# Top-2 gates of a mixture-of-experts layer applied to the expert tiles' output rows on VectorE, with tanh values that travel with the rows

## The chip, the cores and the metric

The kernel runs on one core of a Trainium2 chip. The metric is the device time of one execution in microseconds. One execution was recorded by the hardware profiler; the rows below are of that one. In them PE is TensorE, DVE is VectorE, ACT is ScalarE, POOL is GpSimd and SP is SyncE, whose queue issues most of the DMAs.

## The reference, cut to what matters

`x` has 4 x 1024 tokens of width 128. A neighbour attention comes first, then a feed-forward layer with one shared expert and eight routed ones, of which each token uses two:

```python
x = x + attention(layernorm(x))
xf = layernorm(x)                                    # 4096 tokens
routing = softmax(xf @ router_w.T + router_b)        # over 8 experts
sel_w, sel_idx = top_k(routing, 2)
sel_w = sel_w / sel_w.sum(-1)                        # the two gates of a token
out = x + ffn_shared(xf) + sum(sel_w[k] * ffn_expert[sel_idx[k]](xf) for k in (0, 1))
# ffn(x) = gelu(x @ w1.T + b1) @ w2.T + b2, inner width 512
```

With l1 and l2 the two largest logits, the gates are 1/(1+exp(l2-l1)) and exp(l2-l1)/(1+exp(l2-l1)), which is 0.5 + 0.5 tanh((l1-l2)/2) and 0.5 - 0.5 tanh((l1-l2)/2).

## The kernel before, in words

All five engines run one instruction stream each, written out by hand in one order per engine, with semaphores between them; nothing is reordered by a scheduler, so an instruction that waits holds everything behind it on its engine.

**Front part, batches 0 to 3.** Attention, layer norm and routing go batch by batch (`choose`, L962 to L982, picks the two experts on VectorE; its last line, L982, keeps the logit gap in `gap`). The normalized rows lie in `rows[c % 2]`, each of `ROW` = 130 words: 128 values, at column D the row number that its output will have in `yg` (2 x token, L515), at column D+1 its first expert (L977). GpSimd then scatters each row twice into the HBM table `xg`, by expert (`scatter`, L521, 16 indirect DMAs for each batch), once the batch's `rows_ready` has seen the normalized rows and the positions (`routed`).

**Slot tiles.** The table is worked off in 23 tiles of 512 rows (`SLOT_TILES`), each of one expert. The five streams are `slot_pe`, `slot_act`, `slot_dve`, `put_tile` (GpSimd) and `load_tile` (SP), each with a step index i. In step i TensorE transposes the rows of tile i+1 (L1455), does the first layer of tile i (L1478 to L1480: a high and a low part make three matmuls for each of four chunks), transposes back the output of tile i-2 (L1461, `back`) and does the second layer of tile i-1 (L1493 to L1495). ScalarE evicts the transposed rows (L778), does the GELUs (L799, and again into `h_hi` for chunks 1 and 3, L801), evicts `back`'s result into `y_sb` (L783) and adds the output bias (L811, `yt`). VectorE works out the destination rows `y_rows` (L1206), the low part of the transposed rows (L1210), the high parts of chunks 0 and 2 (L1219) and the low parts of all four chunks (L1221). In the last step with a first layer (`last_up`) `back` stands ahead of the first layer. GpSimd copies four destination indices (L598), waits for `y_sb` and scatters its 4 x 128 rows into `yg` (L604), four DMAs a tile. SP loads the rows of tile i+3 (L430) and two halves of weights (L421).

**Shared expert and end.** The shared expert has eight tiles; six run ahead of the slot tiles, two (6 and 7) behind them (L1357 to L1376, L682 to L693, L1003 to L1011). Then:
- SP waits for all scatters (L469), loads `yg` back in eight pieces of 512 KB (L471), where each token has both of its rows, and stores eight pieces of the output (L475).
- ScalarE turns `gap` into exp (L831), VectorE makes `gate1` and `gate2` of it (L1233 to L1235).
- For each of the eight pieces ScalarE multiplies the second half by `gate1` (L838, four instructions), VectorE does x += first half x `gate2` (L1244, four instructions), GpSimd adds the scaled half (L615).

The order of steps on VectorE in the slot tiles is that of `slot_dve`:

```python
if runs(i, -1, tiles):  # tile i+1: y_rows (L1206), then xs_lo (L1210)
if runs(i, 0, tiles):   # tile i, chunks 0..3: wait gelu, wait down(i-1), h_hi (L1219; 0 and 2), h_lo (L1221)
```

Of the kernel before, what the change touches and what calls it, by code (L numbers as in the profile page):

```python
# [5 lines left out]
P = 128  # L6
# [22 lines left out]
ROW = D + 2  # L29
# [7 lines left out]
def preln_local_attention_moe(nc, x, attn_w, bo, sw1_t, sb1, sw2_t, sb2, rb,  # L37
# [12 lines left out]
    with ExitStack() as ctx:  # L50
# [41 lines left out]
        gate1 = sb("gate1", [P, TILES])  # L92
        gate2 = sb("gate2", [P, TILES])
# [103 lines left out]
        y_rows = sb("y_rows", [P, SJ * SLOT_TILES], int32)  # L197
        y_row = [sb(f"y_row{i}", [P, SJ], int32) for i in range(2)]
# [63 lines left out]
        gap_ready, gap_exp = sem("gap_ready"), sem("gap_exp")  # L262
# [5 lines left out]
        gates, scaled = sem("gates"), sem("scaled")  # L268
# [19 lines left out]
        class SlotPhase(Phase):  # L288

            def __init__(self, name):  # L290
# [6 lines left out]
                self.idx = sem(f"{name}_idx")  # L297
                self.row = sem(f"{name}_row")
# [84 lines left out]
        def _(sp):  # L383
# [41 lines left out]
            def load_rows(sp, k, par):  # L425

                wait(sp, ex.tin, k - 1)
                wait(sp, ex.idx, k - 1)
                row = sp.value_load(slot_row[0:1, bass.ds(k, 1)], min_val=0, max_val=PAD_ROW)
                sp.dma_start(xs[par], xg[bass.ds(row, SLOT), :].rearrange("(j p) c -> p j c", p=P))\  # L430
                    .then_inc(ex.rows_in[par], 16)
# [48 lines left out]
        def _(pool):  # L480
# [44 lines left out]
            def rows_ready(c):  # L525
                pool.wait_ge(norm2, 2 * (c + 1))
                pool.wait_ge(routed, c + 1)

# [82 lines left out]
            for n, g4 in enumerate(Y_ORDER):  # L611
                pool.wait_ge(scaled, n + 1)
                pool.wait_ge(second_in, n + 1)
                part = x_all[:, g4 * 4:(g4 + 1) * 4, :]
                g.tensor_tensor(part, y_back[g4][:, :, D:2 * D], part, ALU.add).then_inc(summed, 1)  # L615


        @block.scalar
        def _(act):
# [20 lines left out]
            def norm1_half(b, half):  # L640
# [7 lines left out]
                last.then_inc(norm1, 1)  # L648

# [105 lines left out]
            evacuate(3, range(0, 8))  # L755
# [8 lines left out]
            probs_high(3)  # L764
            shared_gelu(0)
            transposed2(2)
            shared_gelu(1, (0, 1))
# [3 lines left out]
            def slot_act(act, i, par, half):  # L771
# [7 lines left out]
                def back():  # L779
                    k = i - 2  # L780
                    act.wait_ge(ph.tout, k + 1)
                    wait(act, ph.y_out[par], (half - 1) * 16 * SJ)
                    a.activation(y_sb[par], bank[TOUT][:, :].rearrange("p (j d) -> p j d", j=SJ), ACT.Copy)\  # L783
                        .then_inc(ph.y, 1)

                last_up = isinstance(i, int) and i == tiles - 1
                if last_up:
                    back()
# [14 lines left out]
                if runs(i, 2, tiles) and not last_up:  # L803
                    back()
# [12 lines left out]
            for i in range(2, SH_BEFORE):  # L817
                shared_gelu(i)
                shared_out(i - 1)
# [9 lines left out]

            act.wait_ge(gap_ready, BATCHES)  # L830
            a.activation(gap[:, :], gap[:, :], ACT.Exp).then_inc(gap_exp, 1)  # L831

            act.wait_ge(gates, 1)
            for g in Y_ORDER:
                act.wait_ge(y_in[g], 16)
                for t in range(4):
                    first = y_back[g][:, t, D:2 * D]
                    last = a.activation(first, first, ACT.Copy, scale=gate1[:, g * 4 + t:g * 4 + t + 1])  # L838
                last.then_inc(scaled, 1)
# [3 lines left out]
        def _(dve):  # L843
# [118 lines left out]
            def choose(c):  # L962
# [19 lines left out]
                v.tensor_tensor(gap[:, c * TB:(c + 1) * TB], m2[:, :], m1[:, :], ALU.subtract).then_inc(gap_ready, 1)  # L982
# [216 lines left out]
            def slot_dve(dve, i, par, half):  # L1199

                ph, tiles = ex, SLOT_TILES
                if runs(i, -1, tiles):
# [5 lines left out]
                                           ALU.is_equal, ALU.add).then_inc(ph.idx, 1)  # L1208
                    dve.wait_ge(ph.xs_hi, k + 1)
                    v.tensor_tensor(xs_lo[kpar], bank[TIN][:, :], xs_hi[kpar].bitcast(fp32),  # L1210
                                    ALU.subtract).then_inc(ph.xs_lo, 1)
                if runs(i, 0, tiles):
# [335 lines left out]
```

## Time and profile before

| | us |
|---|---|
| median of 3 runs (lowest, highest) | 400.6 (400.38, 401.5) |
| the profiled execution | 402.82 |
| its span, first to last instruction | 401.1 |

| engine | busy in the span, us | instructions |
|---|---|---|
| PE | 318.2 (79%) | 1528 |
| DVE | 264.9 (66%) | 689 |
| ACT | 224.2 (56%) | 419 |
| POOL | 224.2 (56%) | 248 |

How to read it: shares over the whole span mix stages with different limits, so the stages are read one by one with a table of windows, then instruction by instruction in the timeline. "Idle before" names what ended an engine's wait. An engine's instructions overlap a little: the spacing of two starts is shorter than the duration shown.

### The profile page before, as it was taken

Reading aid. Unit: us, or ns where it says so; the run is one execution under the profiler, and the core shown is the slowest. Engines: PE = TensorE matmul, PEld = TensorE weight load, DVE = VectorE, ACT = ScalarE, POOL = GpSimd, SP = SyncE. Lnnn points to the kernel's source line nnn. Section 1 sums busy time; section 2 is a strip of 40 time slices with the busy share of each in tenths; the row PEclk is TensorE's granted clock in tenths of the full one; section 3 lists DMA queues with packets and bytes.
Section 4 is the critical chain, followed back from the end, with each engine's and each line's share of the span. In section 5 each row is a group of like instructions: output and inputs, shape, how many; then the busy total and the mean of one; then the engine's idle time right before and its main releaser. Section 6 shows DMA issues by size and latency. Waiting matters only on the chain.

```text
span 401.1 us, 6116 instructions
## 1 busy us (share of the span) xinstructions
PE 318.2 (79%) x1528; PEld 245.3 (61%) x1528; DVE 264.9 (66%) x689; ACT 224.2 (56%) x419; POOL 224.2 (56%) x248
## 2 busy tenths in 40 slices
PE   2488989894797586699789999999999998788100
PEld 2233667562685585587668888888888886566000
DVE  2934688967469759879466676666667667326790
ACT  1185747422404104278668787787878788545830
POOL 8435334408782766778500667666676667663350
PEclk9998999999579688989999999999999999889755
DMA  6827393606132111589657778786878774102941
GB/s 159 244 52 204 104 315 62 236 0 256 51 124 84 48 47 40 166 196 153 139 153 237 236 241 258 220 253 222 260 211 251 243 215 158 51 1 94 348 141 46
DMA packets 50792, 65.35 MB, mean 163 GB/s; under 512 B 5692, under 2 KB 38975, under 8 KB 50768
## 3 DMA queue, kind: packets, MB, share of 16 engines
q1 hardware_dynamic: 44480, 54.14, 46.8%
q0 software_dynamic: 5568, 10.58, 9.5%
q10 hardware_dynamic: 720, 0.36, 0.5%
q8 instruction: 9, 0.15, 0.2%
q14 instruction: 15, 0.12, 0.1%
HBM read 43.71 MB, written 23.17 MB: 167 GB/s over the span
## 4 chain that ended last, share of the span: by engine, by line
PE 46%; DVE 10%; ACT 5%; issue 3%; DVEq 0%; POOLq 0%; ACTq 0%
PE bank L1480 5%; PE bank L1478 5%; PE bank L1479 5%; PE bank L1495 5%; PE bank L1494 5%; PE bank L1493 5%; DVE x_all L1244 4%; PE bank L1461 3%; PE bank L1455 2%; PE bank L1306 1%; ACT h_hi L685 1%; PE bank L1369 1%; PE bank L1370 1%; PE bank L1371 1%; ACT h_sb L682 1%
## 5 line engine op out<-in xcount | busy, mean ns | idle before, releaser
L604 POOL DMA_INDIRECT expert_outputs<-y_sb,y_row x92 | 93.5, 1016 | 69.2 <-ACT y_sb L783 46.5
L521 POOL DMA_INDIRECT rows_by_expert<-rows,pos x64 | 66.9, 1045 | 29.3 <-issue 18.2
L799 ACT ACTIVATE h_sb<-bank,b_tile 128x512 f32<-128x512 f32 x92 | 62.0, 704 | 32.9 <-PE bank L1495 32.1
L1221 DVE TENSOR_TENSOR h_lo<-h_sb,h_hi 128x512 fp32r<-128x512 f32 x92 | 63.1, 692 | 22.2 <-ACT h_hi L801 20.6
L1478 PE MATMUL bank<-work 128*128 128x512 f32 x92 | 38.5, 418 | 0.0
L1493 PE MATMUL bank<-h_hi,work 128*128 128x512 f32 x92 | 38.3, 416 | 0.0
L1495 PE MATMUL bank<-h_hi,work 128*128 128x512 f32 x92 | 36.6, 398 | 0.0
L1480 PE MATMUL bank<-work 128*128 128x512 f32 x92 | 36.5, 397 | 0.0
L1494 PE MATMUL bank<-h_lo,work 128*128 128x512 f32 x92 | 36.5, 397 | 0.0
L1479 PE MATMUL bank<-work 128*128 128x512 f32 x92 | 36.4, 396 | 0.0
L682 ACT ACTIVATE h_sb<-bank,sb_sb 128x512 f32<-128x512 f32 x32 | 21.8, 694 | 24.2 <-PE bank L1359 21.4
L801 ACT ACTIVATE h_hi<-bank,b_tile 128x512 fp32r<-128x512 f32 x46 | 31.9, 693 | 0.0
L1275 PE MATMUL bank<-arena,wcomb 128*128 128x512 f32 x48 | 27.2, 689 | 4.9 <-ACT arena L711 4.4
L1306 PEld LDWEIGHTS bank<-attn_sb,arena 128*128 128x128 f32 x192 | 27.0, 224 | 3.7 <-DVE arena L906 3.3
L1306 PE MATMUL bank<-attn_sb,arena 128*128 128x128 f32 x192 | 27.5, 310 | 2.2 <-DVE xt_lo L956 1.4
L1219 DVE CAST h_hi<-h_sb 128x512 fp32r<-128x512 f32 x46 | 19.6, 426 | 13.6 <-PE bank L1495 13.6
L713 ACT ACTIVATE arena<-bank,bcomb 128x512 f32<-128x512 f32 x24 | 16.4, 686 | 19.6 <-PE bank L1275 19.5
L685 ACT ACTIVATE h_hi<-bank,sb_sb 128x512 fp32r<-128x512 f32 x28 | 19.4, 695 | 12.6 <-PE bank L1371 12.5
L906 DVE TENSOR_TENSOR arena<-bank,arena 128x384 f32<-128x384 f32 x32 | 16.5, 550 | 13.1 <-issue 8.3
L1210 DVE TENSOR_TENSOR work<-bank,work 128x512 fp32r<-128x512 f32 x23 | 15.9, 692 | 13.9 <-ACT work L778 13.9
L1286 PE MATMUL bank<-arena,score_mask 128*128 128x384 f32 x64 | 21.7, 488 | 2.0 <-DVE arena L895 2.0
L1005 DVE TENSOR_TENSOR h_lo<-h_sb,h_hi 128x512 fp32r<-128x512 f32 x32 | 21.1, 689 | 2.9 <-ACT h_hi L685 2.3
(186 smaller groups left out, 718.3 us busy)
## 6 DMA issues: line engine op xcount, KB each, us to landing
work<-expert_weights SPq DMA_DIRECT2D x46, 512.0 KB
expert_weights<-work SPq DMA_DIRECT2D x16, 512.0 KB, 3.4
xs<-rows_by_expert SPq DMA_DIRECT2D x23, 260.0 KB, 4.1
arena<-expert_outputs SPq DMA_DIRECT2D x6, 512.0 KB, 6.4
h_sb<-ew_t SPq DMA_DIRECT2D x10, 256.0 KB, 4.3
rows_by_expert<-pad_rows SPq DMA_DIRECT2D x9, 260.0 KB
x_all<-x SPq DMA_DIRECT2D x4, 512.0 KB, 5.5
x_all<-bo POOLq DMA_DIRECT2D x4, 512.0 KB, 6.3
```

The lines of the kernel that those rows point to most:

```text
L521: g.indirect_dma_start(xg[:, :], bass.IndirectOffsetOnAxis(ap=pos[:, c * TB + t:c * TB + t + 1], axis=0), rows[c % 2][:, t, :], None).then ...
L604: g.indirect_dma_start(yg[:, :], bass.IndirectOffsetOnAxis(ap=y_row[par][:, j:j + 1], axis=0), y_sb[par][:, j, :], None, bounds_check=last ...
L799: last = a.activation(h_sb[:, c, :], bank[UP[c]][:, :], ACT.Gelu_apprx_tanh, bias=bias)
L801: last = a.activation(h_hi[:, c, :], bank[UP[c]][:, :], ACT.Gelu_apprx_tanh, bias=bias)
L1221: v.tensor_tensor(h_lo[:, c, :], h_sb[:, c, :], h_hi[:, c, :].bitcast(fp32), ALU.subtract).then_inc(ph.h_lo, 1)
L1306: last = m.matmul(bank[5 + half][:, t * D:(t + 1) * D], weighted[half][:, n, t * P:(t + 1) * P], wo_sb, start=(n == 0), stop=(n == NEIGH - 1))
L1478: m.matmul(to, w_hi, hi, start=True, stop=False)
L1479: m.matmul(to, w_hi, lo, start=False, stop=False)
L1480: m.matmul(to, w_lo, hi, start=False, stop=True).then_inc(ph.up, 1)
L1493: m.matmul(bank[DOWN][:, :], w_hi, h_hi[:, c, :], start=(c == 0), stop=False)
L1494: m.matmul(bank[DOWN][:, :], w_hi, h_lo[:, c, :], start=False, stop=False)
L1495: m.matmul(bank[DOWN][:, :], w_lo, h_hi[:, c, :], start=False, stop=(c == FC - 1))\
```

## The change

The gate is applied to each tile's output rows before they are scattered, so that at the end the two rows of a token are only added. Every row carries the tanh value in a 131st word.

- `ROW` becomes D + 3. For each batch ScalarE writes tanh(0.5 gap) into column D+2 of `rows` (`gate`), and `scatter` waits for it (`gates`). `gap` is now m1 - m2. `gate(0)` stands in the middle of `evacuate(3)`, `gate(1)` ahead of `shared_gelu(0)`, `gate(2)` behind `transposed2(2)`, `gate(3)` behind `shared_gelu(2)`.
- In each slot step VectorE makes `side` (+0.5 or -0.5) and `y_gate` = side x tanh, and evicts `back`'s result itself with the gate in one instruction (`gated`), ahead of chunk 3's work. ScalarE's `back` is removed.
- SP's load of a tile's rows also waits for `y_gate`, the last reader of the buffer.
- At the end the exponential, the gates' arithmetic, ScalarE's and GpSimd's passes go; VectorE adds both halves, two instructions for each piece.

```diff
-ROW = D + 2
+ROW = D + 3
@@ load_rows (SP)
                 wait(sp, ex.idx, k - 1)
+                wait(sp, ex.gate, k - 1)
@@ rows_ready (GpSimd)
                 pool.wait_ge(routed, c + 1)
+                pool.wait_ge(gates, c + 1)
@@ end (GpSimd)
-            for n, g4 in enumerate(Y_ORDER):
-                pool.wait_ge(scaled, n + 1)
-                pool.wait_ge(second_in, n + 1)
-                part = x_all[:, g4 * 4:(g4 + 1) * 4, :]
-                g.tensor_tensor(part, y_back[g4][:, :, D:2 * D], part, ALU.add).then_inc(summed, 1)
@@ ScalarE
+            def gate(c):
+                act.wait_ge(gap_ready, c + 1)
+                if c >= 2:
+                    act.wait_ge(scattered[c - 2], 16 * 2 * TB)
+                a.activation(rows[c % 2][:, :, D + 2], gap[:, c * TB:(c + 1) * TB], ACT.Tanh, scale=0.5)\
+                    .then_inc(gates, 1)
...
-            evacuate(3, range(0, 8))
+            evacuate(3, range(0, 6))
+            gate(0)
+            evacuate(3, range(6, 8))
...
             probs_high(3)
+            gate(1)
             shared_gelu(0)
             transposed2(2)
+            gate(2)
             shared_gelu(1, (0, 1))
...
-                def back():
-                    k = i - 2
-                    act.wait_ge(ph.tout, k + 1)
-                    wait(act, ph.y_out[par], (half - 1) * 16 * SJ)
-                    a.activation(y_sb[par], bank[TOUT][:, :].rearrange("p (j d) -> p j d", j=SJ), ACT.Copy)\
-                        .then_inc(ph.y, 1)
...
                 shared_gelu(i)
+                if i == 2:
+                    gate(BATCHES - 1)
                 shared_out(i - 1)
...
-            act.wait_ge(gap_ready, BATCHES)
-            a.activation(gap[:, :], gap[:, :], ACT.Exp).then_inc(gap_exp, 1)
-
-            act.wait_ge(gates, 1)
-            for g in Y_ORDER:
-                act.wait_ge(y_in[g], 16)
-                for t in range(4):
-                    first = y_back[g][:, t, D:2 * D]
-                    last = a.activation(first, first, ACT.Copy, scale=gate1[:, g * 4 + t:g * 4 + t + 1])
-                last.then_inc(scaled, 1)
@@ slot_dve (VectorE), behind y_rows of tile k = i + 1
+                    wait(dve, ph.gate, k)
+                    v.tensor_scalar(side[:, :], xs[kpar][:, :, D + 1], slot_expert[:, bass.ds(k, 1)], -0.5,
+                                    ALU.is_equal, ALU.add).then_inc(ph.side, 1)
+                    dve.wait_ge(ph.side, k + 1)
+                    v.tensor_tensor(y_gate[:, bass.ds(k * SJ, SJ)], side[:, :], xs[kpar][:, :, D + 2],
+                                    ALU.mult).then_inc(ph.gate, 1)
...
+                def gated():
+                    k = i - 2
+                    dve.wait_ge(ph.tout, k + 1)
+                    dve.wait_ge(ph.gate, k + 1)
+                    wait(dve, ph.y_out[par], (half - 1) * 16 * SJ)
+                    v.scalar_tensor_tensor(y_sb[par], y_gate[:, bass.ds(k * SJ, SJ)].unsqueeze(2).to_broadcast([P, SJ, D]),
+                                           0.5, bank[TOUT][:, :].rearrange("p (j d) -> p j d", j=SJ),
+                                           ALU.add, ALU.mult).then_inc(ph.y, 1)
+
+                last_up = isinstance(i, int) and i == tiles - 1
+                if last_up:
+                    gated()
                 if runs(i, 0, tiles):
                     for c in range(FC):
+                        if c == FC - 1 and runs(i, 2, tiles) and not last_up:
+                            gated()
...
+                elif runs(i, 2, tiles):
+                    gated()
@@ end (VectorE)
-            dve.wait_ge(gap_exp, 1)
-            link(v.tensor_scalar(gate2[:, :], gap[:, :], 1.0, None, ALU.add))
-            link(v.reciprocal(gate1[:, :], gate2[:, :]))
-            v.tensor_tensor(gate2[:, :], gate1[:, :], gap[:, :], ALU.mult).then_inc(gates, 1)
             dve.wait_ge(sh.y, SH_TILES)
-            dve.wait_ge(gates, 1)
-            for g in Y_ORDER:
+            for n, g in enumerate(Y_ORDER):
                 dve.wait_ge(y_in[g], 16)
-                for t in range(4):
-                    tile = g * 4 + t
-                    ins = v.scalar_tensor_tensor(x_all[:, tile, :], y_back[g][:, t, 0:D], gate2[:, tile:tile + 1],
-                                                 x_all[:, tile, :], ALU.mult, ALU.add)
-                ins.then_inc(second_in, 1)
+                part = x_all[:, g * 4:(g + 1) * 4, :]
+                v.tensor_tensor(part, y_back[g][:, :, 0:D], part, ALU.add).then_inc(second_in, 1)
+                dve.wait_ge(second_in, n + 1)
+                v.tensor_tensor(part, y_back[g][:, :, D:2 * D], part, ALU.add).then_inc(summed, 1)
```

## Rows read from the trace of the kernel before

**Rows 1.** Windows: length, busy PE, PEld, DVE, ACT, POOL; PE clock, DMA share, GB/s

```profile
220.00:330.00 110.00, 110.00 (x552) 89.80 (x550) 74.20 (x137) 88.04 (x155) 74.47 (x86) 1.00 0.79 239
330.00:360.00 30.00, 23.97 (x101) 19.05 (x100) 12.15 (x22) 17.30 (x30) 20.18 (x25) 0.89 0.24 72
...
342.00:344.50 2.50, 2.50 (x8) 2.18 (x9) 0.00 (x0) 0.72 (x2) 1.94 (x2) 0.50 0.12 35
```

**Rows 2.** Timeline of one steady slot tile: start us, us, instruction, idle before

```profile
282.61 1.37 DVE L1221 TENSOR_TENSOR h_lo<-h_sb,h_hi 128x512 fp32r<-128x512 f32 x2
283.90 0.22 DVE L1206 SCALAR_TENSOR_TENSOR y_rows<-xs,slot_expert 128x4 f32 x1
284.76 0.69 DVE L1210 TENSOR_TENSOR work<-bank,work 128x512 fp32r<-128x512 f32 x1 [0.64 <-ACT work L778]
285.81 0.43 DVE L1219 CAST h_hi<-h_sb 128x512 fp32r<-128x512 f32 x1 [0.37 <-PE bank L1495]
287.92 0.69 DVE L1221 TENSOR_TENSOR h_lo<-h_sb,h_hi 128x512 fp32r<-128x512 f32 x1 [0.95 <-ACT h_hi L801]
```

**Rows 3.** Timeline of the first slot steps

```profile
203.63 0.22 DVE L1206 SCALAR_TENSOR_TENSOR y_rows<-xs,slot_expert 128x4 int32<-128x4 f32 x1
203.76 0.68 DVE L1210 TENSOR_TENSOR work<-bank,work 128x512 fp32r<-128x512 f32 x1
204.59 0.63 PE L1455 MATMUL bank<-ident,xs 128*128 128x128 f32 x4 [1.61 <-DVE work L1210]
```

**Rows 4.** Timeline of the last slot steps

```profile
340.19 1.36 DVE L1221 TENSOR_TENSOR h_lo<-h_sb,h_hi 128x512 fp32r<-128x512 f32 x2
340.70 0.62 ACT L783 ACTIVATE y_sb<-bank 128x512 f32<-128x512 f32 x1
341.95 1.11 PE L1461 MATMUL bank<-ident,yt 128*128 128x128 f32 x4 [2.86 <-ACT yt L811]
351.81 1.12 PE L1461 MATMUL bank<-ident,yt 128*128 128x128 f32 x4 [2.39 <-ACT yt L811]
354.35 0.97 POOL L604 DMA_INDIRECT expert_outputs<-y_sb,y_row  x1 [1.40 <-ACT y_sb L783]
```

**Rows 5.** Timeline of the end

```profile
368.22 0.66 PE L1376 MATMUL bank<-ident,yt 128*128 128x128 f32 x4 [1.73 <-ACT yt L693]
372.35 1.28 ACT L831 ACT_TABLE_LOAD   x1
373.08 0.69 DVE L1011 TENSOR_TENSOR x_all<-bank,x_all 128x512 f32<-128x512 f32 x1 [3.48 <-PE bank L1376]
373.65 0.23 ACT L831 ACTIVATE gap<-gap 128x32 f32<-128x32 f32 x1
388.59 1.26 POOL L615 TENSOR_TENSOR x_all<-arena,x_all 128x512 f32<-128x512 f32 x1 [0.82 <-DVE x_all L1244]
390.67 1.26 POOL L615 TENSOR_TENSOR x_all<-arena,x_all 128x512 f32<-128x512 f32 x1 [0.82 <-DVE x_all L1244]
```

**Rows 6.** One line's instructions, ns min/median/max: L1244 on VectorE

```profile
L1244 DVE SCALAR_TENSOR_TENSOR x_all<-arena,gate,x_all x24: 337/341/1399, 374.8 to 390.2; 128x128 f32<-128x128 f32 x24
```

**Rows 7.** Landing of L475 (stores), then windows as in rows 1

```profile
DMA to landing us min/median/max: 2.3/2.3/4.1
...
368.50:371.00 2.50, 2.50 (x15) 2.10 (x13) 0.69 (x1) 0.00 (x0) 0.00 (x0) 1.00 1.01 349
393.00:394.00 1.00, 0.00 (x0) 0.00 (x0) 0.00 (x0) 0.00 (x0) 0.00 (x0) 0.50 0.82 229
```

**Rows 8.** Timeline around the gate of batch 3

```profile
173.57 1.18 POOL L521 DMA_INDIRECT rows_by_expert<-rows,pos  x1 [0.28 <-POOL rows L515]
175.16 0.70 ACT L693 ACTIVATE yt<-bank,sb_sb 128x512 f32<-128x512 f32 x1
177.09 0.60 PE L1376 MATMUL bank<-ident,yt 128*128 128x128 f32 x4
215.25 0.39 SPq L430 DMA_DIRECT2D xs<-rows_by_expert  x1
```

More of the change, by code:

```diff
@@ L91, in preln_local_attention_moe @@
         xt_lo = sb("xt_lo", [P, TOKENS], fp32r)
-        gate1 = sb("gate1", [P, TILES])
-        gate2 = sb("gate2", [P, TILES])
         pos1 = sb("pos1", [P, TILES], int32)
@@ L197, in preln_local_attention_moe @@
         y_rows = sb("y_rows", [P, SJ * SLOT_TILES], int32)
+        side = sb("side", [P, SJ])
+        y_gate = sb("y_gate", [P, SJ * SLOT_TILES])
         y_row = [sb(f"y_row{i}", [P, SJ], int32) for i in range(2)]
@@ L261, in preln_local_attention_moe @@
         ranks = sem("ranks")
-        gap_ready, gap_exp = sem("gap_ready"), sem("gap_exp")
+        gap_ready, gates = sem("gap_ready"), sem("gates")
         routed = sem("routed")
@@ L267, in preln_local_attention_moe @@
         biases = sem("biases")
-        gates, scaled = sem("gates"), sem("scaled")
         pad_out = sem("pad_out")
@@ L297, in __init__ @@
                 self.idx = sem(f"{name}_idx")
+                self.side = sem(f"{name}_side")
+                self.gate = sem(f"{name}_gate")
                 self.row = sem(f"{name}_row")
@@ L778, in slot_act @@
                     a.activation(xs_hi[1 - par], bank[TIN][:, :], ACT.Copy).then_inc(ph.xs_hi, 1)
-                def back():
-                    k = i - 2
-                    act.wait_ge(ph.tout, k + 1)
-                    wait(act, ph.y_out[par], (half - 1) * 16 * SJ)
-                    a.activation(y_sb[par], bank[TOUT][:, :].rearrange("p (j d) -> p j d", j=SJ), ACT.Copy)\
-                        .then_inc(ph.y, 1)
-                last_up = isinstance(i, int) and i == tiles - 1
-                if last_up:
-                    back()
                 if runs(i, 0, tiles):
@@ L802, in slot_act @@
                         last.then_inc(ph.gelu, 1)
-                if runs(i, 2, tiles) and not last_up:
-                    back()
                 if runs(i, 1, tiles):
@@ L981, in choose @@
                 v.tensor_tensor(either[:, :, :], sel1[:, :, :], sel2[:, :, :], ALU.add).then_inc(chosen, 1)
-                v.tensor_tensor(gap[:, c * TB:(c + 1) * TB], m2[:, :], m1[:, :], ALU.subtract).then_inc(gap_ready, 1)
+                v.tensor_tensor(gap[:, c * TB:(c + 1) * TB], m1[:, :], m2[:, :], ALU.subtract).then_inc(gap_ready, 1)
             def place(c):
```

## The prediction

> **What bounds the kernel now.** I read the windows by stage first. From 220 to 330 us, the steady slot tiles, TensorE is busy 110.00 of 110 us at the full granted clock, VectorE 74.20 and ScalarE 88.04 [rows 1]. There only TensorE's work counts, and anything that the other two gain or lose is hidden while no wait on TensorE comes of it. From 330 to 360 us TensorE is busy 23.97 of 30 us: the slot tiles run out and it waits for other engines. Then I read the timelines of four places: a steady tile, the first slot steps, the last ones, and the end. A tile is 32 TensorE instructions (24 of the two layers, 8 transposes), so the 552 are 17.25 tiles of 6.38 us each, and VectorE is busy 4.30 us of a tile [rows 1]. In a steady tile it waits three times: 0.64 us for ScalarE's xs_hi, 0.37 us for TensorE's second layer, 0.95 us for h_hi of chunk 1 [rows 2]. In the first steps TensorE itself waits 1.61 us for VectorE's L1210 [rows 3]. In the last ones it waits 2.86 and 2.39 us for ScalarE's yt [rows 4]. At the end nothing is left for TensorE: the last shared rows are added at 373.08, a table load, an exp and three small VectorE instructions stand before the first gated piece, and the last GpSimd addition starts at 390.67 and ends at 391.93 [rows 5].
>
> **The end.** Pieces leave every 390.67 - 388.59 = 2.08 us [rows 5]. The shape of that: a GpSimd addition of 1.26 us, then 0.82 us idle for VectorE. A gating instruction of VectorE takes 0.34 us, but up to 1.40 us [rows 6]: the one that runs beside a GpSimd addition is stretched by about its length, so the two engines take turns. The Trainium skill's GPSIMD Engine Reference (1. Specifications) says that GpSimd's SBUF interfaces are shared with VectorE, whose instructions with two SBUF inputs contend; by that rule, the trace agrees.
>
> After the change VectorE is alone. Its first addition can start behind L1011, at 373.08 + 0.69 = 373.77. A 128x512 addition costs 0.69 us (L1221 with two SBUF inputs, L1011 with one from PSUM [rows 2, 5]); the second of a piece waits for the first, the overlap of neighbours and that wait about cancel, so a piece costs 1.38 us and eight 11.0 us: the last ends at 384.8, against 391.93. **-7.1 us.**
>
> Next late are the DMAs. 4.19 MB come back and 2.10 MB go out, 6.29 MB. They move 349 GB/s from 368.5 on [rows 7], so all take 18.0 us, to 386.5, if the queues never run dry. The last store lands 2.3 us after its issue when alone, 4.1 at most, behind loads [rows 7]: 387.1 to 388.9. I take 2.9 us, nearer the lone one since the loads are over by then (4.19 MB at 349 GB/s is 12.0 us, 380.5, and the last piece is needed at 383.4). **+0.6 us given back**, bounds 0 and 1.8. What stands behind the last store (to 401.1) is fixed.
>
> **The steady tile.** VectorE gets `gated`, `side` and `y_gate`. The trace has no scalar_tensor_tensor from PSUM with a broadcast input; below it is bounded by 0.69 us (L1210 reads PSUM in that shape), above by 1.40 us (the worst L1244). I take 0.69, the nearer shape. The small ones are like L1206, 0.22 us each [rows 2]. Added: 0.69 + 0.44 = 1.13 us, at most 1.84. `gated`'s own input is made by L1461 right behind the first layer, before the gelu of chunk 3 exists, so it fills a place where VectorE is only working off its queue. The three waits are 1.96 us together; 4.30 + 1.13 = 5.43 us of 6.38. So the time for TensorE is **0**, for both bounds. Without that cover every microsecond costs 21 tiles' worth. ScalarE loses L783, 0.62 us a tile, and is not the bound: 0. GpSimd's scatter waits for y_sb some tenths longer; it is busy 74.47 of 110 us [rows 1] and catches up, and SP's row load, two tiles ahead, waits 0.4 us more for y_gate; behind it in SP's queue stands only the half of the weights that waits for TensorE's next second layer anyway: 0. Rows are 524 bytes, not 520: 0.8% more bytes in the xs loads and scatters, hidden.
>
> **The first steps.** Between L1206 and L1210 of tile 1 come `side` and, behind a wait for it, `y_gate`. L1210 follows L1206 after 0.13 us now [rows 3]; after the change it follows after 0.13 + 0.22 + 0.04 + 0.13 = 0.52 us (0.04 us estimated for a wait on one's own result). TensorE waits for this, so **+0.4 us**; bounds 0.1 (two small spacings hidden) and 1.65: a TensorE wait of 1.73 us left the clock alone [rows 5], one of 2.39 us was followed by the lower level [rows 4], and this one grows from 1.61 to 2.0. That level costs half of 2.5 us, 1.25 us [rows 1].
>
> **The last steps.** L1461 at 341.95 waits for yt, which stands behind y_sb on ScalarE. Without y_sb it could start 0.48 us earlier, but it also needs the output bank, now freed by `gated` on VectorE: the first L1221 of the pair at 340.19 is over at 340.86 (1.36 - 0.69), `gated` ends at 341.55, TensorE starts at 341.6. **-0.35 us.** The wait is then still 2.5 us, above the 2.39 that lowered the clock to 1.2 GHz, so I expect no gain from that; 0 and -1.25 are the bounds. What follows moves along, GpSimd's last scatters too: they wait for y_sb of tile 21 at 354.35 [rows 4].
>
> **The gates.** A tanh on 128x8 costs ScalarE at most 0.23 us, as the exp [rows 5]. `gate(0)`, `gate(1)` and `gate(2)` stand where ScalarE next waits for TensorE's results in the stream; were none of them hidden they would cost 0.7 us. `gate(3)` stands before yt at 175.16: +0.2 us, hidden, since TensorE takes up yt's result only at 177.09 [rows 8]. It comes 1.9 us after the first scatter of batch 3 was issued (173.57), so those 16 scatters end 1.9 us later; their first reader is the row load at 215.25 [rows 8]. At 1.5 us each, an estimate from its 1.18 us busy and 0.28 us idle, they end near 199, 16 us ahead of it: 0.
>
> Whether tanh and the kernel's gelu live in one table no row shows. ScalarE: Activation LUTs of the Trainium skill (Table sets: the hidden batching unit) lists tanh beside exp, and for gelu only says that the tanh-approximated one is separate; by that page each gate behind the gelu's load could switch tables twice. I take none and carry it as a rival.
>
> **Sum.** -7.1 + 0.6 + 0.4 - 0.35 = -6.45, say -6.4 us. The profiled execution, 402.82, becomes 396.4; it lies 2.2 above the median of the runs, 400.6, which becomes **394.2**.
>
> **Rivals.**
> - A, forecast (0.70): the end gives 6.5, the loop hides all. 392.3 to 396.
> - B, VectorE's added work shows in some tiles (0.13): a wait of 0.1 us on TensorE in each of 21 tiles, 2.1 us: 396.3. Against it: 1 us of VectorE's waits is left.
> - C, table switches (0.05): a load is 1.28 us [rows 5]. Two and the tanh at `gate(3)` put yt at 175.16 off by 2.8 us, TensorE by some 1.5 (it takes up yt's result at 177.09 [rows 8], which would come at 178.7): 395.7. Against: ScalarE's copies, identities and gelus of the slot tiles run with no load between them, so a table holds several functions. The page named speaks for it.
> - D, slower (0.07): VectorE becomes the bound of the loop. It decides when the added work passes 6.38 - 4.30 = 2.08 us a tile. If `gated` costs 1.40 us [rows 6] and one of the small instructions with two SBUF inputs waits out a GpSimd DMA instruction of 0.97 us [rows 4], the sum is 1.40 + 0.44 + 0.97 = 2.81, 0.73 over, x 21 = 15.3 us: 400.6 - 6.4 + 15.3 = 409.5. For: the stretched L1244 shows that VectorE can be held by GpSimd, which is busy through the loop [rows 1]. Against: there L1221, with two SBUF inputs, keeps 0.69 us beside those DMA instructions [rows 2].
> - E, the stores drain at the rate of a lone one, 229 GB/s [rows 7] (0.05): the 2.10 MB take 9.2 us from 380.5, to 389.7, 2.0 us more than in A: 396.2.
>
> A measurement of this kernel tells about 0.3% (1.2 us) from no change. Faster: A, B, C, E nearly whole, 0.89; within: 0.04, between B and D; slower 0.07. The range, 392.3 to 397.3, takes in the kept clock (-1.25 and some), both bounds of the stores, the lowered clock of the first steps, and B, C and E; it leaves out D.
>
> **What would show it.** Right: TensorE still busy 110 of 110 in the steady stretch; one L1210 and one new evict of about 0.69 us per tile; two additions of 0.69 us per piece, pieces every 1.4 us; no table load behind the gelu's; last store some 6.5 us earlier against the last L1011. Wrong: new waits of TensorE on `work` (L1210) or `h_lo` in the loop; `gated` over 1 us; pieces that wait for y loads.

## The result, and the profile after

The gated kernel takes 388.19 us (median of 4 runs, 387.94 to 389.0) against 401.05 us (4 runs, 400.38 to 402.26): a ratio of 0.9676, 95% interval 0.9643 to 0.9709. The forecast, 394.2 us with a range from 392.3 to 397.3, had the sign right and the size wrong: twice the gain came, and it lies below the range. The profiled execution took 389.0 us, span 387.2; the one of before 402.82, span 401.1.

First the windows of the kernel after, in the stretches of [rows 1] and the last stores' (columns as there):

```profile
220.00:330.00 110.00, 110.00 (x552) 90.60 (x551) 87.33 (x191) 79.71 (x138) 74.11 (x86) 1.00 0.78 239
330.00:360.00 30.00, 24.29 (x110) 19.17 (x108) 17.03 (x32) 15.62 (x27) 21.38 (x25) 0.94 0.25 73
342.00:344.50 2.50, 2.50 (x14) 2.13 (x15) 1.10 (x2) 0.69 (x1) 1.60 (x2) 1.00 0.34 132
380.00:386.00 6.00, 0.00 (x0) 0.00 (x0) 3.12 (x5) 0.00 (x0) 0.00 (x0) 0.50 1.15 346
```

The steady stretch is what it was for TensorE, 552 instructions in 110 us, while VectorE went from 74.20 to 87.33 us and ScalarE from 88.04 to 79.71. New is the clock in the third row: 1.00 where [rows 1] has 0.50; over the whole of 330 to 360 us it is 0.94 against 0.89, since one stretch at the lower level is left of two.

A steady tile on VectorE (timeline, the counterpart of [rows 2]):

```profile
276.42 0.69 DVE L1228 TENSOR_TENSOR h_lo<-h_sb,h_hi 128x512 fp32r<-128x512 f32 x1
277.03 0.68 DVE L1210 SCALAR_TENSOR_TENSOR y_sb<-y_gate,bank 128x512 f32<-128x512 f32 x1
277.63 0.68 DVE L1228 TENSOR_TENSOR h_lo<-h_sb,h_hi 128x512 fp32r<-128x512 f32 x1
278.23 0.22 DVE L1193 SCALAR_TENSOR_TENSOR y_rows<-xs,slot_expert 128x4 f32 x1
278.37 0.22 DVE L1197 TENSOR_SCALAR side<-xs,slot_expert 128x4 f32<-128x4 f32 x1
278.71 0.17 DVE L1200 TENSOR_TENSOR y_gate<-side,xs 128x4 f32 x1
278.79 0.68 DVE L1203 TENSOR_TENSOR work<-bank,work 128x512 fp32r<-128x512 f32 x1
```

`gated` is one instruction of 0.68 us, `side` and `y_gate` 0.22 and 0.17. L1203 doesn't wait for xs_hi here, where [rows 2] has 0.64 us of such a wait.

TensorE's waits in the first and the last slot steps and for the last shared tile (timeline; the first two answer to [rows 3] and [rows 4]):

```profile
204.92 0.63 PE L1456 MATMUL bank<-ident,xs 128*128 128x128 f32 x4 [1.95 <-DVE work L1203]
341.96 0.63 PE L1462 MATMUL bank<-ident,yt 128*128 128x128 f32 x4 [2.54 <-DVE y_sb L1210]
350.44 0.66 PE L1462 MATMUL bank<-ident,yt 128*128 128x128 f32 x4 [2.39 <-ACT yt L807]
371.06 0.65 PE L1377 MATMUL bank<-ident,yt 128*128 128x128 f32 x4 [0.78 <-ACT yt L697]
```

The end (timeline; the counterpart of [rows 5]), then the landing of the stores, L477, as in [rows 7]:

```profile
371.76 0.69 DVE L998 TENSOR_TENSOR x_all<-bank,x_all 128x512 f32<-128x512 f32 x1 [3.52 <-PE bank L1377]
372.48 0.69 DVE L1245 TENSOR_TENSOR x_all<-arena,x_all 128x512 f32<-128x512 f32 x1
373.21 0.69 DVE L1247 TENSOR_TENSOR x_all<-arena,x_all 128x512 f32<-128x512 f32 x1
373.82 0.68 DVE L1245 TENSOR_TENSOR x_all<-arena,x_all 128x512 f32<-128x512 f32 x1
...
382.50 0.69 DVE L1247 TENSOR_TENSOR x_all<-arena,x_all 128x512 f32<-128x512 f32 x1
```

```profile
DMA to landing us min/median/max: 3.6/5.4/7.3
```

VectorE alone starts a piece every 1.34 us (372.48 to 373.82), and the last ends at 383.19. Nothing of this explains 13.9 us of span. What does is the closing code, the instructions at the end of each engine's stream, all put under L50 by the trace. A DRAIN is one of them; it ends some time after the last instruction ahead of it on its engine, and its length counts from when it is taken up, so only its end tells something. The view of that line gives each instruction's length in ns and its start. Before:

```profile
L50 DVEq DRAIN  x1: 6272/6272/6272, 384.3 to 384.3; - x1
L50 POOLq DRAIN  x1: 10202/10202/10202, 390.6 to 390.6; - x1
L50 SPq COMPARE_BRANCH  x1: 38/38/38, 394.3 to 394.3; - x1
L50 SPq EVENT_SEMAPHORE  x1: 17/17/17, 401.0 to 401.0; - x1
```

And after, with GpSimd's last instruction from the timeline:

```profile
L50 POOLq DRAIN  x1: 12678/12678/12678, 362.3 to 362.3; - x1
L50 DVEq DRAIN  x1: 730/730/730, 382.5 to 382.5; - x1
L50 SPq COMPARE_BRANCH  x1: 38/38/38, 386.9 to 386.9; - x1
L50 SPq EVENT_SEMAPHORE  x1: 17/17/17, 387.2 to 387.2; - x1
```

```profile
365.06 1.00 POOL L607 DMA_INDIRECT expert_outputs<-y_sb,y_row  x1 [0.31 <-issue]
```

SyncE's COMPARE_BRANCH comes when its wait for the last store is over. Before, the stores were there at 394.3, and the core still ran to 401.1; the one thing that is still running is on GpSimd: its DRAIN ends at 390.6 + 10.2 = 400.8, that is 8.9 us behind its last addition, which ends at 391.93 [rows 5]. After, it ends at 362.3 + 12.7 = 375.0, again 8.9 us behind the last instruction (366.06), but now that is under VectorE's pieces. The span ends 0.3 us behind the stores.

So the 13.9 us, cut where both traces have the same event:

| stretch | before | after | difference |
|---|---|---|---|
| to the end of TensorE's wait in the first steps | 204.59 | 204.92 | +0.33 |
| from there to the start of L1461/L1462 in the last steps | 137.36 | 137.04 | -0.32 |
| from there to the transposes of the last shared tile | 30.44 | 29.10 | -1.34 |
| from there until the last store is there | 21.9 | 15.8 | -6.1 |
| from there to the end of the span | 6.8 | 0.3 | -6.5 |

The first row is no clean effect of the change: the wait itself grew by 0.34 us, and what stands ahead of it varies by up to 4 us between profiled executions (below); that it cancels here is chance. The third row is mostly the granted clock, by the third row of the windows above.

The last shared tile's transposes start at 371.06 above, and before at:

```profile
372.39 0.66 PE L1376 MATMUL bank<-ident,yt 128*128 128x128 f32 x4 [0.78 <-ACT yt L693]
```

### The profile page after: what moved, and what is told of

It reads as the page before. It is cut to its first block, busy times and chain, and to the rows that moved or that the text cites. A ratio compares the mean times of both kernels' runs of the same rounds, so it can differ in the third digit from the quotient of the medians.

```text
span 387.2 us, 6138 instructions
## 1 busy us (share of the span) xinstructions
PE 316.7 (82%) x1528; PEld 244.8 (63%) x1528; DVE 277.0 (72%) x739; ACT 202.2 (52%) x366; POOL 213.5 (55%) x240
## 4 chain that ended last, share of the span: by engine, by line
PE 44%; DVE 10%; DMA 3%; issue 3%; SPq 2%; ACT 2%; ACTq 0%; DVEq 0%
PE bank L1481 6%; PE bank L1479 5%; PE bank L1496 5%; PE bank L1480 5%; PE bank L1494 5%; PE bank L1495 5%; DMA xs<-rows_by_expert 3%; PE bank L1462 3%; PE bank L1456 3%; DVE x_all L1247 1%; PE bank L1307 1%; DVE x_all L1245 1%; SPq L449 1%; SPq L450 1%; DVE rows L935 1%
## 5 line engine op out<-in xcount | busy, mean ns | idle before, releaser
L607 POOL DMA_INDIRECT expert_outputs<-y_sb,y_row x92 | 94.7, 1030 | 67.9 <-DVE y_sb L1210 44.4
L523 POOL DMA_INDIRECT rows_by_expert<-rows,pos x64 | 65.7, 1027 | 31.8 <-issue 18.2
L1494 PE MATMUL bank<-h_hi,work 128*128 128x512 f32 x92 | 38.7, 420 | 0.0
L1496 PE MATMUL bank<-h_hi,work 128*128 128x512 f32 x92 | 37.0, 402 | 0.0
L717 ACT ACTIVATE arena<-bank,bcomb 128x512 f32<-128x512 f32 x24 | 16.4, 686 | 19.5 <-PE bank L1276 19.4
L689 ACT ACTIVATE h_hi<-bank,sb_sb 128x512 fp32r<-128x512 f32 x28 | 19.5, 695 | 12.3 <-PE bank L1372 12.2
L1226 DVE CAST h_hi<-h_sb 128x512 fp32r<-128x512 f32 x46 | 19.7, 429 | 5.9 <-PE bank L1496 4.8
L499 POOL TENSOR_TENSOR work<-yt,work 128x512 fp32r<-128x512 f32 x6 | 7.5, 1268 | 25.9 <-ACT work L665 25.9
```

Of the source, the lines that this page charges most:

```text
L523: g.indirect_dma_start(xg[:, :], bass.IndirectOffsetOnAxis(ap=pos[:, c * TB + t:c * TB + t + 1], axis=0), rows[c % 2][:, t, :], None).then ...
L607: g.indirect_dma_start(yg[:, :], bass.IndirectOffsetOnAxis(ap=y_row[par][:, j:j + 1], axis=0), y_sb[par][:, j, :], None, bounds_check=last ...
L1494: m.matmul(bank[DOWN][:, :], w_hi, h_hi[:, c, :], start=(c == 0), stop=False)
L1496: m.matmul(bank[DOWN][:, :], w_lo, h_hi[:, c, :], start=False, stop=(c == FC - 1))\
```

## The experiments

Differences of a microsecond or two are read from such stretches, not from medians: kernels that are the same up to the first slot steps come there between 200.91 and 204.92 us in their profiled executions, and the medians carry that. Each of the three groups of runs below has its own runs of the kernel before beside it (medians 402.51, 401.6 and 400.47), but none has the gated kernel again, so a comparison of a later median with its 388.19 us is good to some 1.5 us, the distance of the medians of before.

**Is GpSimd's closing DRAIN the missing half?** Theory D says that it ends some 9 us behind GpSimd's last instruction, whatever that is; rival R that only real work of GpSimd's does this, or that the end hangs on something else. The gated kernel gets a memset of one column on GpSimd that waits for the eighth sum:

```diff
+            pool.wait_ge(summed, 8)
+            g.memset(half_neg[:, 0:1], -0.5)
```

> The changed kernel, and one more GpSimd instruction, a memset of one column, behind the last sum. Theory D: GpSimd's closing DRAIN ends about 8.9 us after GpSimd's last instruction (391.93 to 400.8 before, 366.1 to 375.0 after), and it, not the stores, ended the kernel before. Then the memset at 383.3 moves the end from 387.2 to about 392.3: +5.1 us, 393.3 us. Rival R: what stood behind the last store before belongs to GpSimd's eight large additions or to the stores, and a tiny instruction costs nothing: 388.2 us, unchanged.

Measured: 392.98 us (4 runs, 392.11 to 393.8), ratio 0.9754 (0.9726 to 0.9782). The memset, then the view of L50:

```profile
382.74 0.10 POOL L613 MEMSET half_neg<- 128x1 f32 x1 [17.19 <-DVE x_all L1249]
```

```profile
L50 POOLq DRAIN  x1: 9015/9015/9015, 382.7 to 382.7; - x1
L50 SPq COMPARE_BRANCH  x1: 38/38/38, 386.4 to 386.4; - x1
```

The stores are there at 386.4 and the DRAIN ends at 391.7. From the transposes of the last shared tile to the end of the span it is 21.5 us (370.54 to 392.0) against 16.1 in the gated kernel: an instruction of 0.10 us costs 5.3 us there. The medians are 4.8 us apart. D holds.

The same memset behind the fifth sum (`summed, 5`), so that the DRAIN ends near the stores:

> The same with the memset behind the fifth of the eight sums, at about 379.2. Theory D: DRAIN ends at 388.2, 1 us behind the end of the changed kernel: +1.0 us, 389.2 us, and in the profile the DRAIN ends 8.9 us after the memset. Rival R: unchanged, 388.2 us.

Measured: 387.88 us (4 runs, 386.16 to 389.78), ratio 0.9646 (0.9599 to 0.9693). By time alone this settles nothing, since the two expectations are 1 us apart and the runs spread over 3.6. In its trace the memset is at 375.65, the DRAIN takes 9.0 us again, and the span ends at 384.9, 0.3 us behind it and 1.8 us behind the COMPARE_BRANCH (383.1). Against `late_pool8`, of the same group and different only in which sum the memset waits for, the median is 5.1 us lower.

**The same on the kernel before.** GpSimd's eight additions go to VectorE, and everything else stays, the gating instructions of the end too:

```diff
-                g.tensor_tensor(part, y_back[g4][:, :, D:2 * D], part, ALU.add).then_inc(summed, 1)
...
+                dve.wait_ge(second_in, n + 1)
+                dve.wait_ge(scaled, n + 1)
+                v.tensor_tensor(part, y_back[g][:, :, D:2 * D], part, ALU.add).then_inc(summed, 1)
```

> The kernel before, with only GpSimd's eight additions moved to VectorE, behind its own gating instructions of the same piece. Theory D: a piece costs VectorE 4 x 0.27 + 0.69 + 0.04 = 1.8 us, the last of eight ends at 374.8 + 14.4 = 389.2 instead of 391.93, the last store lands at 391.5, and nothing stands behind it since GpSimd ended at 365.5: span 392, 9 us shorter, 392 us. Rival R (6.8 us stand behind the last store whatever GpSimd does): span 398.3, 398 us.

Measured: 392.74 us (4 runs, 390.91 to 394.31), ratio 0.9768 (0.974 to 0.9795). Its last pieces on VectorE:

```profile
382.80 1.13 DVE L1239 SCALAR_TENSOR_TENSOR x_all<-arena,gate,x_all 128x128 f32<-128x128 f32 x4
383.97 0.69 DVE L1245 TENSOR_TENSOR x_all<-arena,x_all 128x512 f32<-128x512 f32 x1
384.58 1.13 DVE L1239 SCALAR_TENSOR_TENSOR x_all<-arena,gate,x_all 128x128 f32<-128x128 f32 x4
```

Four gating instructions take 1.13 us together, none is stretched any more (the longest of the 32 is 0.35 us, against 1.40 before), and a piece takes 1.78 us instead of 2.08. So the stretch goes with GpSimd's addition, as it does if the two take turns, and one engine does the work of both in less time.

Then the same with a memset of GpSimd's behind the last sum:

```diff
+            pool.wait_ge(summed, 8)
+            g.memset(half_neg[:, 0:1], -0.5)
```

> The one before, with a memset of one column on GpSimd behind the last sum. Theory D: DRAIN ends at 389.3 + 8.9 = 398.2, so 6.2 us more than without the memset: 398 us. Rival R: the same time as without it.

Measured: 398.62 us (4 runs, 398.3 to 398.83), ratio 0.9899 (0.9879 to 0.9919): 5.9 us given back by an instruction that does next to nothing. COMPARE_BRANCH is at 389.9, the end of the span at 396.9. By the stretches behind the last shared tile's transposes (372.39 before, 369.75 in `before_dve_adds`) moving the additions gives 9.3 us: the stores are there after 19.1 us instead of 21.9, which is 2.9 for the shorter pieces, and 0.4 us instead of 6.8 stand behind them, which is 6.4 for the DRAIN.

**How much room has VectorE in the loop?** `gated`'s instruction is done once or three times more ahead of the real one, into spare tiles:

```diff
+                    for n in range(1):
+                        v.scalar_tensor_tensor(y_spare[n][:, :, :], y_gate[:, bass.ds(k * SJ, SJ)].unsqueeze(2).to_broadcast([P, SJ, D]),
+                                               0.5, bank[TOUT][:, :].rearrange("p (j d) -> p j d", j=SJ),
+                                               ALU.add, ALU.mult)
```

> The gated kernel with gated's instruction done once more ahead of it, into a spare tile (0.68 us more of VectorE per slot tile). Theory L (the loop has room, since only TensorE's work counts there): TensorE stays busy 110.0 of 110 us from 220 to 330, VectorE goes from 87.3 to about 99 of 110, and only the last steps show it, where y_sb stands before the transposes: up to +0.7 us twice, 388.2 to 389.6 us. Theory V (VectorE's work shows in each tile): 0.68 us x 21 tiles, 402 us.

Measured: 393.88 us (6 runs, 390.48 to 395.28), ratio 0.9821 (0.9768 to 0.9874), 1.45% of before more than the gated kernel: 5.8 us. Theory L missed. The windows from 220 to 330, and the place where the loss arises:

```profile
220.00:330.00 110.00, 108.65 (x531) 86.26 (x530) 92.11 (x197) 76.55 (x132) 68.60 (x83) 1.00 0.77 232
```

```profile
278.20 0.68 DVE L1215 SCALAR_TENSOR_TENSOR y_sb<-y_gate,bank 128x512 f32<-128x512 f32 x1
278.94 0.42 PEld L1467 LDWEIGHTS bank<-ident,yt 128*128 128x128 f32 x4 [0.36 <-DVE y_sb L1215]
```

The program makes the output transposes wait for y_sb, since `gated` reads the bank that they write. The profile names this wait only in some tiles, but in all 19 tiles from 212 to 340 us the transposes' first weight load starts 0.05 to 0.12 us behind the end of y_sb, so nothing is left between the two. In the gated kernel y_sb is over at 277.03 + 0.68 = 277.71 and the same load starts at:

```profile
278.05 0.14 PEld L1462 LDWEIGHTS bank<-ident,yt 128*128 128x128 f32 x1
```

That is 0.34 us later, and 0.12 to 0.44 over its tiles, most of them from 0.22 to 0.34. So the room is 0.1 to 0.3 us. From the first steps to the last, without the wait at their end, the gated kernel takes 137.04 - 2.54 = 134.50 us, this one 141.93 - 3.16 = 138.77: 0.2 us a tile. The other 0.6 us of the longer wait and 1.6 us of the lower clock behind it come on top. TensorE's busy share (108.65 of 110) shows little of the loss; the number of its instructions, 531 against 552, shows it.

> The gated kernel with gated's instruction done three times more (2.04 us more of VectorE per slot tile, 5.10 + 2.04 = 7.14 of a tile of 6.42). Theory L: now VectorE is the bound; each steady tile grows by at least 0.7 us, TensorE waits for h_lo or work, 388.2 + 21 x 0.7 = 403, and with its other waits kept (0.94 us a tile) up to 423. Had VectorE's load nothing to do with the loop's time: 388 to 390.

Measured: 417.05 us (4 runs, 414.75 to 417.5), ratio 1.0389 (1.0327 to 1.0452). That is within Theory L's 403 to 423, but not by the waits that it named: TensorE is busy 92.29 of 110 us and waits for y_sb, not for h_lo or work, in every tile (some 1.2 to 1.5 us); a tile takes 7.8 us (waits end at 345.38, 353.20, 360.94). VectorE shows 95.30 us busy of 110 and still waits 0.84 us a tile for ScalarE's h_hi. So even here it is not its sum that binds, but the round: y_sb, TensorE's transposes and what stands behind them up to the next first layer, ScalarE's h_hi, VectorE's work up to the next y_sb. The two runs agree on its length. The spare instructions start 0.60 us (one) and 1.79 us (three) ahead of y_sb; a tile takes 6.63 us (110 us, 531 instructions, 32 a tile) and 7.80 us (451). Without them the round is 6.03 and 6.01 us, against TensorE's 6.38.

**Does the place of `gated` count?** It goes behind chunk 3, the one edit:

```diff
-                        if c == FC - 1 and runs(i, 2, tiles) and not last_up:
-                            gated()
...
-                elif runs(i, 2, tiles):
+                if runs(i, 2, tiles) and not last_up:
                     gated()
```

> The gated kernel with gated placed behind VectorE's work on chunk 3 of each slot tile, instead of ahead of it. Theory: in the last steps TensorE's wait for y_sb (2.54 us at 341.96) grows by the one h_lo (0.69 us) or so to about 3.2 us, +0.7 us in all; in the steady loop the second layer's result is taken later, and TensorE still is busy all the time: 388.9. Rival: the place of gated inside a tile counts nowhere, 388.2, or it costs in each tile, +0.2 us x 21, 392.

Measured: 394.66 us (4 runs, 392.31 to 397.39), ratio 0.986 (0.9787 to 0.9933). The rival's second half holds (it costs in each tile), and more: nothing is added on VectorE, and yet 0.26 us a tile is lost (143.22 - 3.23 = 139.99 against 134.50), by the same wait:

```profile
279.72 0.42 PEld L1460 LDWEIGHTS bank<-ident,yt 128*128 128x128 f32 x4 [0.44 <-DVE y_sb L1210]
```

The wait in the last steps grew from 2.54 to 3.23 us, as the theory had it.

**The eviction back on ScalarE**, in its old place and without a gate (this leaves the gating of the rows out; `side` and `y_gate` stay):

```diff
+                    a.activation(y_sb[par], bank[TOUT][:, :].rearrange("p (j d) -> p j d", j=SJ), ACT.Copy)\
+                        .then_inc(ph.y, 1)
...
-                    v.scalar_tensor_tensor(y_sb[par], y_gate[:, bass.ds(k * SJ, SJ)].unsqueeze(2).to_broadcast([P, SJ, D]),
-                                           0.5, bank[TOUT][:, :].rearrange("p (j d) -> p j d", j=SJ),
-                                           ALU.add, ALU.mult).then_inc(ph.y, 1)
```

> The gated kernel with the eviction of the output rows back on ScalarE, where the kernel before has it, without a gate (it leaves the gating out; side and y_gate stay). Forecast's terms: steady loop 0, last steps +0.35 us (y_sb stands before yt on ScalarE again), so 388.5. Rival: moving it off ScalarE gave more, since TensorE's transposes wait for yt there three times: 389.5 to 390.

Measured: 385.69 us (6 runs, 384.42 to 391.43), ratio 0.9635 (0.9578 to 0.9692). Neither expectation has that median. Its profiled execution comes to the first steps at 200.91, 4.0 us before the gated kernel's, and from there to the end of the span takes 182.5 us against 182.3; the wait in the last steps is 2.87 against 2.54 us. So by stretches the forecast's terms stand (no loss in the loop, last steps +0.33). The interval overlaps the gated kernel's, 0.9643 to 0.9709, so the lower median shows no gain; in the profiled execution the difference lies ahead of the slot tiles.

**xs_lo ahead of the small instructions** on VectorE (the lines come ahead of y_rows and go behind y_gate):

```diff
+                    dve.wait_ge(ph.xs_hi, k + 1)
+                    v.tensor_tensor(xs_lo[kpar], bank[TIN][:, :], xs_hi[kpar].bitcast(fp32),
+                                    ALU.subtract).then_inc(ph.xs_lo, 1)
```

> The gated kernel with xs_lo (L1203) placed ahead of y_rows, side and y_gate on VectorE. If the three small instructions ahead of it are on the path in the first slot step (TensorE waits 1.95 us for L1203 at 204.92), that wait shortens by 0.3 to 0.6 us and the kernel takes 387.7; in the steady loop xs_lo then waits for xs_hi again (0.6 us a tile) and nothing changes. Rival: this wait holds back other instructions behind it on VectorE, so the time is the same or longer, 388.2 to 389.

Measured: 387.44 us (6 runs, 384.3 to 388.81), ratio 0.9661 (0.961 to 0.9711), not to be told from the gated kernel. The wait in the first steps is 1.47 instead of 1.95 us, and behind it everything takes as long (182.2 us). The term is shown at its place.

**What holds the end now?** Two edits and both with the last one. `direct`: the scatters of the last three tiles take their row numbers from y_rows, without GpSimd's copy ahead of each.

```diff
+                    direct = isinstance(k, int) and k >= SLOT_TILES - 3
+                    if direct:
+                        rows_at = y_rows[:, k * SJ:(k + 1) * SJ]
...
-                            yg[:, :], bass.IndirectOffsetOnAxis(ap=y_row[par][:, j:j + 1], axis=0),
+                            yg[:, :], bass.IndirectOffsetOnAxis(ap=rows_at[:, j:j + 1], axis=0),
```

> The gated kernel, whose last three tiles' scatters take their row numbers from y_rows directly instead of from a copy that GpSimd makes ahead of each. GpSimd's last scatters and the loads of y behind them come up to 3 us earlier (loads now issued from 367.2). The pieces still start behind the last shared addition, so VectorE's chain ends as before, 15.8 us behind the start of the last transposes; if the stores are held up by the loads' backlog, the last lands up to 1 us earlier: 387.2. If VectorE's chain alone sets the end: 388.2.

`early_pieces`: three pieces are added while the last shared tile is computed; its own addition stands behind them.

```diff
-        Y_ORDER = list(range(2, Y_GROUPS)) + [0, 1]
+        Y_ORDER = [2, 3, 4, 5, 0, 1, 6, 7]
...
+                if n == EARLY_PIECES:
+                    shared_add(SH_BEFORE + 1)
```

> The gated kernel with three pieces of the sum added while the last shared tile is still computed, and the order of the pieces changed to fit. If the loads of y, which start at 367.2, hold them back, this gives under 1 us (387.4); if they came in time, VectorE's chain would end 3 x 1.33 = 4 us earlier (384.2), up to what the transfers let through.

`best`: both, and xs_lo first.

> The gated kernel with direct, early_pieces and xs_lo first together. Loads of y up to 3 us earlier, three pieces in VectorE's waits for the last shared tile, 0.5 us of the first slot step: the end is then set by the transfers. 3 us gained by the loads, 0.5 by the first step: 384.7 to 385.5. GpSimd's last scatter then ends near 362, its closing DRAIN near 371, far ahead of the stores, so that no part of it shows. Rival, that the stores wait for the bandwidth of the loads however early the pieces come: 386 to 387.

Measured, with the time from the last shared tile's transposes to the end of the span, which is 16.1 us in the gated kernel:

| | median, us | ratio, interval | last transposes to end |
|---|---|---|---|
| direct | 387.23 (383.32 to 388.93) | 0.9663 (0.9602 to 0.9724) | 14.9 |
| early_pieces | 387.59 (384.89 to 390.86) | 0.97 (0.9647 to 0.9754) | 16.0 |
| best | 386.56 (383.09 to 387.49) | 0.9639 (0.9584 to 0.9693) | 14.0 |

In `direct` VectorE's chain starts and runs as before, and the end still comes 1.3 us earlier: its stores land in 2.3/3.7/5.6 us (minimum, median, maximum) against 3.6/5.4/7.3, because the loads are out of their way (issued from 361.7, 5.8 us ahead of the last transposes; 3.9 in the gated kernel). In `early_pieces` the first piece waits 2.87 us for its load, and little is left of the three pieces' start: VectorE is done 11.5 us behind the last transposes instead of 12.1, and the stores are there no earlier. From the issue of the first load until the last store is there it is 19.7 us in the gated kernel, 19.6 in `early_pieces` and 19.4 in `best`; only in `direct` it is 20.3, where the last store lands 2.3 us after its issue and VectorE's chain sets the end. So the transfers set the end of the gated kernel, 1.3 us beyond what VectorE's chain and a lone store would give. In `best` VectorE is done 4.1 us before the COMPARE_BRANCH (379.6 and 383.7), and the DMA share is 1.15 until then:

```profile
380.00:383.00 3.00, 0.00 (x0) 0.00 (x0) 0.00 (x0) 0.00 (x0) 0.00 (x0) 0.50 1.15 345
```

`best` gains 2.1 us at the end and 0.5 us in the first steps by its trace, less than the 3.5 that I expected; its median lies in the rival's 386 to 387, and its stores do wait for the transfers. Its clock fell behind the wait in the last steps, which hides 1.6 us of the gain. Its interval overlaps the gated kernel's, so that it is the faster of the two is shown by the stretches, not by the ratio.

## Why the prediction was wrong

**The step that failed** is one sentence: "What stands behind the last store (to 401.1) is fixed." It was 6.8 us, the largest term of the end after the pieces, and I put it down as constant without a row for it. 6.5 of it was GpSimd's closing DRAIN, running from GpSimd's last instruction, and the change takes GpSimd's last instruction away by 25.9 us. The forecast less this, 394.2 - 6.5 = 387.7, is 0.5 us from the median, which is in part luck: of the 13.9 us by the traces I had 6.4, and the rest is 6.5 for the DRAIN, 1.3 for the clock in the last steps and 0.3 for the pieces, less 0.7 for the stores. `late_pool8` and `before_dve_adds_late_pool` show the DRAIN from both sides: one memset puts 5.3 and 6.6 us more between the stores and the end of the span.

Point by point:
- The end, -7.1: the last piece ends 19.5 us behind the last transposes before (391.93 - 372.39), 12.1 after (383.19 - 371.06): -7.4. A piece is 1.34 us, not 1.38. That the two engines had taken turns holds (`before_dve_adds`).
- Given back by the stores, +0.6, bounds 0 and 1.8: the last store lands 3.6 us after its issue, against the 2.3 of the lone one: +1.3. I had the last store alone, since the loads are over by then. But the stores begin at 374.15, with loads issued up to 374.1 that take up to 8.1 us to land, and the backlog stays: the DMA share is 1.15 up to 386 us at 346 GB/s, not the 229 of a lone store. `direct`, with earlier loads, brought the last store back to 2.3 us. Right in kind, mis-sized by 0.7.
- The steady tile, 0: right for the change as it is (134.50 us between the first and the last steps, in both), and wrong in its bounds. I said that up to 1.84 us of added work would cost nothing, since VectorE's waits are 1.96 us together. With 1.13 + 0.68 = 1.81 us (`gated_plus1`) it cost 0.2 us a tile. The sum of waits was the wrong measure: what counts is how long y_sb is over before TensorE wants its bank, 0.1 to 0.3 us, or by the length of the round 0.35. Rival D's point of decision, 2.08 us, was therefore too high for work ahead of y_sb, and its mechanism another: when y_sb is over, not VectorE's load. That the change itself fitted in was right, but with much less to spare than I wrote.
- The durations: `gated` 0.68 us (0.69 taken), `side` 0.22, `y_gate` 0.17.
- The first steps, +0.4: the wait grew from 1.61 to 1.95, +0.34, and the clock stayed. The bound with a lower clock is real: in `late_pool8` it fell behind the same wait of 1.95 us, and the way to the last steps took 138.63 us instead of 137.0.
- The last steps, -0.35: -0.32. The clock, expected to fall and carried as a bound of -1.25: it stayed, -1.34. That is luck and no gain to count on, since the same wait was followed by the lower level in `best` (below).
- The gates, 0: four tanh of 0.20 to 0.22 us each, and no table load comes of them. ScalarE's loads after are two:

```profile
L700 ACT ACT_TABLE_LOAD x1 | 1.3, 1283 | 3.2 <-issue 3.2
L671 ACT ACT_TABLE_LOAD x1 | 1.3, 1283 | 0.0
```

Before there was a third, for the exp of the end, which went. The first tanh (79.8) stands among exps, the other three (122.37, 148.47, 174.79) behind the gelu's load at 105.2. Rival C is out. The Trainium skill's ScalarE: Activation LUTs (Table sets: the hidden batching unit) lists tanh beside exp and leaves open which table holds the tanh-approximated gelu; here a tanh follows and precedes that gelu with no load between, so the table loaded for it has both.

## What to carry to other kernels

Read the whole tail, closing code included, and ask of each engine when it issues its last instruction: here GpSimd costs 8.9 us from there, so it has to be finished early, however small the work is. Room in a loop is not the sum of an engine's waits; it is the time between the end of the one instruction that frees or fills something and the moment that the bound engine takes it up, and moving that instruction by one neighbour (0.26 us a tile here) can cost more than adding new ones behind it (`side` and `y_gate`, nothing). Where medians differ by less than the runs scatter, compare stretches between the same events of two traces.

## What the runs showed of the hardware

- GpSimd's closing DRAIN ends 8.9 us behind its last instruction in all cases above, whether that is an addition of 1.26 us (391.93 to 400.8), a DMA instruction (366.06 to 375.0) or a memset of 0.10 us (382.84 to 391.7). VectorE's ends with VectorE's last instruction (382.5 + 0.73, and 383.19). What GpSimd's does in that time stays open. All these kernels issue indirect DMAs on GpSimd earlier on; whether the DRAIN is as long without them no run here shows.
- The clock after a wait of TensorE is not given by the wait's length alone. The wait of TensorE for the output bank in the last steps was followed by the lower level, 1.2 GHz (the next wait ends some 10 us later), after 2.86 us in the kernel before and in `before_dve_adds_late_pool`, and not (8.5 us later) in `before_dve_adds` (2.86) and `act_evict` (2.87). After 2.54 us it stayed at 2.4 GHz in six executions and fell in one, `best`:

```profile
339.30:340.30 1.00, 0.94 (x7) 0.88 (x8) 0.52 (x1) 0.00 (x0) 0.30 (x1) 1.00 0.82 311
340.30:344.40 4.10, 4.10 (x12) 3.20 (x11) 0.69 (x1) 0.69 (x1) 3.19 (x4) 0.58 0.03 5
```

  TensorE starts there at full clock and falls a microsecond later. After 3.16 us or more it fell in all three (`gated_plus1`, `gated_last`, `gated_plus3`). Shorter waits don't spare it: the next wait, of 2.39 us, was followed by the lower level in 13 of the 14 executions (all but `gated_last`), and the one of 1.95 us in the first steps in one of nine (`late_pool8`). What decides stays open; the clock in the last steps is worth 1.2 to 1.6 us a time. The Trainium skill's TensorE: Matmul & The Clock Gate (What's actually happening) says that the chip's window of observation runs free and isn't tied to the kernel's start; that one and the same wait comes out both ways agrees with this.
- The stretch ahead of the slot tiles takes 200.91 to 204.92 us for the same instructions. Between `early_pieces` (200.93) and the gated kernel (204.92) 3.6 of the 4.0 us are there by TensorE's wait for `rows` that ends at 152.57 and 156.14, and 2.6 of them arise behind 137 us, where the granted clock from 137 to 160 us is 0.93 and 0.80: in the gated kernel's execution it stays at the lower level until 143 us. So it is mostly the clock again. That this is also the main part of the scatter of the medians is not shown.
